# Four graph layers on one core: value products by tiles, a bias added behind the division, and a new order of steps

## The diff under test

The value products of both streams (`v`, `wo`, `h1`, `v2`, `v3`) and the two products of weights and values (`pv1`, `pv3`) become four steps each, one for each tile of 128 rows. Layer two's values are copied from PSUM without the bias, by ScalarE in place of VectorE, and the bias is added after the division by the softmax's sum (whose weights add up to one), in four passes in place of two. The statistics of layer two's normalisation get a step for each half (`half_stats`). The lists of PE, DVE, ACT and POOL have a new order; a `<` behind a step means that it works one batch further back.

```diff
     "PE": """
-        A.v.0 A.score0.0 A.score0.1 A.qk.2 A.qk.3 A.score0.2 A.score0.3 B.turn_norm.0 A.turn.0 A.score0.4 A.turn.1
-        B.sums2.0 A.score0.5 B.v2.0 B.factors.0 A.turn.2 A.score0.6 A.turn.3 A.score0.7 A.pv0.0 A.turn.4 A.score0.8
-        A.turn.5 A.score0.9 A.turn.6 A.score0.10 A.turn.7 A.score0.11 A.turn.8 A.score0.12 A.pv0.1 A.turn.9
-        A.score0.13 A.turn.10 A.score0.14 B.pv2.0 A.turn.11 A.score0.15 A.turn.12 B.pv2.1 A.score0.16 A.turn.13
-        A.score0.17 A.pv0.2 A.turn.14 A.score0.18 A.turn.15 B.pv2.2 A.score0.19 A.turn.16 A.score0.20 B.pv2.3
-        A.turn.17 A.score0.21 A.turn.18 A.out0.0 A.score0.22 A.turn.19 A.pv0.3 A.score0.23 A.turn.20 A.score0.24
-        B.pv2.4 A.turn.21 A.score0.25 A.turn.22 B.pv2.5 A.score0.26 A.turn.23 A.score0.27 A.pv0.4 B.pv2.6 A.turn.24
-        A.score0.28 A.turn.25 B.pv2.7 A.score0.29 A.turn.26 A.score0.30 A.pv0.5 A.turn.27 A.score0.31 A.turn.28
-        B.pv2.8 B.pv2.9 A.turn.29 A.turn.30 A.turn.31 A.out0.1 A.pv0.6 A.pv0.7 B.pv2.10 B.pv2.11 A.wo.0 B.out2.0
-        B.pv2.12 B.pv2.13 B.pv2.14 B.pv2.15 A.turn_norm.1 B.out2.1 A.h1.0 A.proj1.0 A.proj1.1 A.score1.0 A.score1.1
-        A.score1.2 A.turn.32 B.turn_norm.1 A.score1.3 A.turn.33 B.v3.0 A.turn_norm_next.0 A.turn.34 B.sums3.0
-        A.qk_next.0 A.qk_next.1 A.turn.35 B.masks_next.0 B.masks_next.1 A.pv1.0 B.masks_next.2 B.masks_next.3
-        B.pv3.0
+        A.v.0 B.masks_next.3< B.pv3.3< A.v.1 A.v.2 A.v.3 A.score0.0 A.score0.1 A.qk.2 A.qk.3 A.score0.2 A.score0.3
+        B.turn_norm.0 A.turn.0 A.score0.4 B.sums2.0 A.turn.1 A.score0.5 A.turn.2 B.v2.0 A.score0.6 A.turn.3
+        A.score0.7 B.v2.1 B.factors.0 B.v2.2 A.turn.4 B.v2.3 A.score0.8 A.turn.5 A.score0.9 A.pv0.0 A.turn.6
+        A.score0.10 A.turn.7 A.score0.11 A.turn.8 A.score0.12 A.turn.9 A.score0.13 A.pv0.1 A.turn.10 A.score0.14
+        A.turn.11 A.score0.15 A.turn.12 A.pv0.2 B.pv2.0 B.pv2.1 A.score0.16 A.turn.13 A.score0.17 B.pv2.2 A.turn.14
+        A.score0.18 A.turn.15 B.pv2.3 A.score0.19 A.turn.16 A.score0.20 B.pv2.4 A.pv0.3 A.turn.17 A.score0.21
+        A.turn.18 A.out0.0 A.score0.22 B.pv2.5 A.turn.19 A.score0.23 A.turn.20 B.pv2.6 A.score0.24 A.turn.21
+        A.score0.25 A.turn.22 A.score0.26 A.turn.23 A.pv0.4 A.score0.27 A.turn.24 A.score0.28 B.pv2.7 A.turn.25
+        A.score0.29 A.turn.26 A.pv0.5 A.score0.30 A.turn.27 A.score0.31 B.pv2.8 B.pv2.9 A.turn.28 A.turn.29
+        A.turn.30 A.turn.31 A.out0.1 A.pv0.6 A.pv0.7 B.pv2.10 B.pv2.11 A.wo.0 A.wo.1 A.wo.2 A.wo.3 B.out2.0 B.pv2.12
+        B.pv2.13 B.pv2.14 B.pv2.15 A.turn_norm.1 B.out2.1 A.h1.0 A.h1.1 A.h1.2 A.h1.3 A.proj1.0 A.proj1.1 A.score1.0
+        A.score1.1 A.score1.2 A.turn.32 B.turn_norm.1 A.score1.3 B.v3.0 B.v3.1 A.turn.33 A.turn_norm_next.0 B.v3.2
+        B.v3.3 A.turn.34 B.sums3.0 A.qk_next.0 A.qk_next.1 A.turn.35 B.masks_next.0 B.masks_next.1 A.pv1.0 A.pv1.1
+        A.pv1.2 A.pv1.3 B.pv3.0 B.masks_next.2 B.pv3.1 B.pv3.2
     """,
     "DVE": """
         B.stats.0 A.score0.0 A.score0.1 B.norm.0 A.qk.2 A.score0.2 A.qk.3 A.score0.3 B.turn_norm.0 A.score0.4
-        A.score0.5 B.sums2.0 B.factors.0 A.score0.6 A.score0.7 A.score0.8 A.score0.9 A.score0.10 B.weights2.0
-        B.weights2.1 A.score0.11 A.score0.12 B.weights2.2 B.weights2.3 A.score0.13 A.score0.14 B.weights2.4
-        A.score0.15 B.weights2.5 B.weights2.6 A.score0.16 A.score0.17 B.weights2.7 A.den0.0 A.score0.18 B.weights2.8
-        B.weights2.9 A.score0.19 B.weights2.10 A.score0.20 B.weights2.11 A.score0.21 B.weights2.12 A.score0.22
-        B.weights2.13 B.weights2.14 B.weights2.15 A.score0.23 A.score0.24 A.score0.25 A.halve0.0 A.score0.26
-        A.score0.27 B.weights2.16 B.weights2.17 A.score0.28 B.weights2.18 B.weights2.19 B.weights2.20 A.score0.29
-        A.score0.30 B.weights2.21 A.score0.31 B.weights2.22 B.weights2.23 A.den0.1 B.weights2.24 B.weights2.25
-        B.weights2.26 B.weights2.27 A.halve0.1 B.weights2.28 B.weights2.29 B.weights2.30 B.weights2.31 A.wo.0
-        A.stats.1 B.out2.0 A.norm.1 A.turn_norm.1 B.out2.1 A.h1.0 B.elu2.0 A.proj1.0 A.proj1.1 B.stats.1 A.score1.0
-        A.score1.1 B.norm.1 A.stats_next.0 B.turn_norm.1 A.score1.2 A.score1.3 A.norm_next.0 B.edge_sums3.0
-        B.edge_sums3.1 A.turn_norm_next.0 B.edge_sums3.2 B.edge_sums3.3 B.edges3.0 A.qk_next.0 A.qk_next.1
-        B.edges3.1 B.edges3.2 B.edges3.3 B.masks_next.0 B.masks_next.1 B.values3.0 B.values3.1 B.values3.2
-        B.values3.3 A.pv1.0 B.masks_next.2 B.masks_next.3 A.elu1.0 B.slope.0 B.slope.1 B.store.0 B.store.1
+        B.sums2.0 A.score0.5 A.score0.6 A.score0.7 B.factors.0 A.score0.8 A.score0.9 A.score0.10 A.score0.11
+        B.weights2.0 A.score0.12 A.score0.13 B.weights2.1 B.weights2.2 A.score0.14 B.weights2.3 B.weights2.4
+        B.weights2.5 A.score0.15 B.weights2.6 B.weights2.7 B.weights2.8 A.den0.0 A.score0.16 A.score0.17
+        B.weights2.9 A.score0.18 B.weights2.10 B.weights2.11 B.weights2.12 B.weights2.13 A.score0.19 A.score0.20
+        B.weights2.14 A.score0.21 B.weights2.15 A.score0.22 A.halve0.0 A.score0.23 A.score0.24 A.score0.25
+        B.weights2.16 A.score0.26 B.weights2.17 A.score0.27 A.score0.28 B.weights2.18 B.weights2.19 A.score0.29
+        B.weights2.20 B.weights2.21 A.score0.30 A.score0.31 B.weights2.22 B.weights2.23 A.den0.1 B.weights2.24
+        B.weights2.25 B.weights2.26 B.weights2.27 A.halve0.1 B.weights2.28 B.weights2.29 B.weights2.30 B.weights2.31
+        A.wo.0 A.wo.1 A.half_stats.0 A.half_stats.1 A.stats.1 B.out2.0 A.norm.1 A.stats_next.0 A.turn_norm.1
+        B.out2.1 B.elu2.0 B.stats.1 A.proj1.0 A.proj1.1 A.score1.0 B.norm.1 A.score1.1 A.norm_next.0 B.turn_norm.1
+        A.score1.2 A.score1.3 A.turn_norm_next.0 B.edge_sums3.0 B.edge_sums3.1 B.edge_sums3.2 B.edge_sums3.3
+        B.edges3.0 A.qk_next.0 A.qk_next.1 B.edges3.1 B.edges3.2 B.edges3.3 B.values3.0 B.values3.1 B.values3.2
+        B.values3.3 B.masks_next.0 B.masks_next.1 A.pv1.0 A.elu1.0 B.masks_next.2 B.masks_next.3 B.slope.0 B.slope.1
+        B.store.0 B.store.1
     """,
     "ACT": """
+        A.v.0 A.exp.0 A.qk.2 A.qk.3 B.turn_norm.0 A.exp.1 A.exp.2 A.turn.0 A.exp.3 A.turn.1 A.turn.2 A.exp.4
+        B.factors.0 A.turn.3 A.exp.5 A.turn.4 A.exp.6 A.exp.7 A.turn.5 A.exp.8 A.turn.6 A.turn.7 A.exp.9 A.turn.8
+        A.exp.10 A.turn.9 A.exp.11 A.exp.12 A.turn.10 A.turn.11 A.exp.13 A.exp.14 A.exp.15 A.turn.12 A.turn.13
...
+        A.turn.28 A.turn.29 A.turn.30 A.turn.31 A.out0.1 A.halve0.1 B.copy2.1 A.turn_norm.1 B.elu2.0 A.h1.0 A.h1.1
+        A.proj1.0 A.proj1.1 A.exp.32 A.turn.32 B.turn_norm.1 A.exp.33 A.exp.34 A.turn.33 A.turn_norm_next.0 A.exp.35
+        B.v3.0 A.turn.34 B.edge_sums3.0 B.edge_sums3.1 B.edge_sums3.2 A.qk_next.0 B.edge_sums3.3 A.qk_next.1
+        A.turn.35 B.edges3.0 B.edges3.1 B.edges3.2 B.edges3.3 A.elu1.0
     """,
...
-            def values(S, b, k, wh, wl, psum):
-
-                if psum is not wo_psum:
+            def values(S, b, k, t, wh, wl, psum):
+
+                if t == 0 and psum is not wo_psum:
                     lo_of(S, b, k)(0)
-                for t in range(NT):
-                    mm = three(S.pair[:, t * D:(t + 1) * D], cols(S.hT_hi, S.hT_lo, t * P, (t + 1) * P),
-                               cols(wh, wl, 0, D), "lhs", hi_of(S, b, k) if t == 0 else None,
-                               lo_of(S, b, k) if t == 0 else None)
-                    if t % (NT // 2) == NT // 2 - 1:
-                        mm.then_inc(psum.sem, 1)
+                mm = three(S.pair[:, t * D:(t + 1) * D], cols(S.hT_hi, S.hT_lo, t * P, (t + 1) * P),
+                           cols(wh, wl, 0, D), "lhs", hi_of(S, b, k) if t == 0 else None,
+                           lo_of(S, b, k) if t == 0 else None)
+                if t % (NT // 2) == NT // 2 - 1:
+                    mm.then_inc(psum.sem, 1)

...
-            def wo(b, s, k):
-                pe.wait_ge(rden_bc_ok.sem, rden_bc_ok.at(b, C))
-                values(A, b, 2, w_hi["Wo"], w_lo["Wo"], wo_psum)
-
-            def h1(b, s, k):
-                values(A, b, 3, w_hi["W1T"], w_lo["W1T"], h1_psum)
+            def wo(b, s, t):
+                if t == 0:
+                    pe.wait_ge(rden_bc_ok.sem, rden_bc_ok.at(b, C))
+                values(A, b, 2, t, w_hi["Wo"], w_lo["Wo"], wo_psum)
+
+            def h1(b, s, t):
+                values(A, b, 3, t, w_hi["W1T"], w_lo["W1T"], h1_psum)

...
-            def rows_product(S, weights, value, psum):
-
-                for i in range(NT):
-                    for j in range(NT):
-                        mm = pe.matmul(S.pair[:, i * D:(i + 1) * D], weights(i, j),
-                                       value[:, j, :], start=j == 0, stop=j == NT - 1)
-                    if i % (NT // 2) == NT // 2 - 1:
-                        mm.then_inc(psum.sem, 1)
-
-            def pv1(b, s, k):
-                pe.wait_ge(kept.sem, kept.at(b, BLOCKS))
-                if b == BATCH - 1:
-                    pe.wait_ge(masked.sem, masked.at(b, BLOCKS))
```

(129 more changed lines are left out.)

## The computation

```python
def _L0_gnn_ref(x, adj, Wq, Wk, Wv, Wo):      # 8 heads of 32
    q, k, v = heads(x @ Wq), heads(x @ Wk), heads(x @ Wv)
    scores = jnp.einsum('bhnd,bhmd->bhnm', q, k) / sqrt_dk
    attn = softmax(where(mask, scores, -inf))
    return relu(attn @ v) @ Wo
def _L1_gnn_ref(x, adjacency_matrix, W, b, attn):
    h = jnp.einsum('bni,oi->bno', x, W) + b
    ha = jnp.einsum('bmi,ij->bmj', h, attn)
    scores = where(adj == 0, -inf, jnp.einsum('bmj,bnj->bmn', ha, h))
    return elu(softmax(scores) @ h)
def _L2_gnn_ref(x, adj, W, a):                # 8 heads of 32, h = x @ W
    e = leaky_relu(s_i[:, :, None, :] + s_j[:, None, :, :], 0.2)
    return elu(softmax(where(adj, e, -inf)) @ h)
def _L3_gnn_ref(h, W, a, adj):                # Wh = h @ W, softmax over axis 1
    e = where(adj > 0, leaky(s_i[:, :, None] + s_j[:, None, :]), -9e15)
    return leaky(softmax(e, axis=1) @ Wh)
...
h = jnp.maximum(_layernorm(x, axis=-1), 0.0)
x = x + layer(h, ...)                         # four times
```

## The kernel as it stood

| what | before |
|---|---|
| median time | 1931.08 us (1925.26 to 1931.71) |
| profiled execution | 1931.1 us, span 1929.3 us |
| PE (TensorE matmuls) busy | 1720.0 us, 89% |
| DVE (VectorE) busy | 1538.4 us, 80% |
| ACT (ScalarE) busy | 1091.3 us, 57% |
| chain that ended last | PE 62%, DVE 20%, ACT 11%, issue 2% |
| granted TensorE clock, mean | 0.975 |

### One profiled run, no edit

The page is one execution under the profiler, slowest core; times in us unless marked ns, Lnnn a source line. Parts: engine busy times, 40 slices in busy tenths (PEclk is TensorE's granted clock), DMA queues, the critical chain, the costliest instruction groups (busy, mean ns, idle before and its releaser), DMA issues.

```text
span 1929.3 us, 38227 instructions
## 1 busy us (share of the span) xinstructions
PE 1720.0 (89%) x14304; PEld 1269.6 (66%) x14304; DVE 1538.4 (80%) x3751; ACT 1091.3 (57%) x2387; POOL 309.9 (16%) x445
## 2 busy tenths in 40 slices
PE   2678999999999999999999999999999999999854
PEld 2466676766768676676857677685767667676723
DVE  4355888888888888888898888888888888888764
ACT  0555658475665748565574846556484656658302
POOL 0202120211212011121202121121212112120000
PEclk8899999999999999999999999999999999999977
DMA  3304122231413223141322313141232314122010
GB/s 90 88 34 106 60 68 76 68 108 34 121 56 81 63 77 100 39 116 56 88 67 74 93 54 102 56 111 56 67 88 63 93 56 117 60 70 75 1 56 11
DMA packets 86518, 139.75 MB, mean 72 GB/s; under 512 B 20288, under 2 KB 30656, under 8 KB 86336
## 3 DMA queue, kind: packets, MB, share of 16 engines
q1 hardware_dynamic: 75584, 112.13, 20.7%
q0 software_dynamic: 10752, 25.18, 4.5%
HBM read 61.47 MB, written 8.65 MB: 36 GB/s over the span
## 4 chain that ended last, share of the span: by engine, by line
PE 62%; DVE 20%; ACT 11%; issue 2%; SPq 1%; DMA 1%; POOL 1%; DVEq 0%; ACTq 0%
PE A_ring L608 11%; PE B_bank L732 8%; PE A_ring L588 6%; PE A_ring L672 6%; PE B_pair L672 6%; PE A_sums L626 5%; ACT probs L798 4%; PE A_ring L467 3%; DVE B_probsT L1105 3%; PE A_ring L473 3%; PE A_ring L468 3%; ACT A_probsT L805 3%; DVE probs L979 2%; ACT B_probsT L854 2%; PE B_pair L517 2%
## 5 line engine op out<-in xcount | busy, mean ns | idle before, releaser
L798 ACT ACTIVATE probs<-probs,neg_max 128x512 f32<-128x512 f32 x576 | 412.1, 719 | 126.3 <-DVE neg_max L979 126.3
L979 DVE CUSTOM_DVE_ANT_0 probs<-A_ring,mask 128x512 f32<-128x512 f32 x576 | 386.0, 687 | 91.6 <-PE A_ring L588 87.9
L805 ACT ACTIVATE A_probsT<-A_ring 128x512 f32<-128x512 f32 x576 | 335.4, 595 | 69.9 <-PE A_ring L608 64.0
L1105 DVE SCALAR_TENSOR_TENSOR B_probsT<-r_all,gf,adjT 128x512 f32<-128x512 f32 x512 | 365.7, 756 | 9.5 <-DMA r_all<-r_rows 7.4
L608 PE MATMUL A_ring<-ident,probs 128*128 128x128 f32 x2304 | 349.0, 276 | 11.6 <-DVE neg_max L979 7.5
L608 PEld LDWEIGHTS A_ring<-ident,probs 128*128 128x128 f32 x2304 | 265.9, 141 | 123.9 <-ACT probs L798 53.5
L588 PE MATMUL A_ring<-k_stack,q_stack 128*128 128x512 f32 x512 | 242.5, 480 | 44.4 <-DMA k_stack<-qk_hi 12.1
L588 PEld LDWEIGHTS A_ring<-k_stack,q_stack 128*128 128x128 f32 x512 | 95.8, 190 | 126.7 <-issue 62.6
L732 PE MATMUL B_bank<-B_probsT,B_val 128*32 128x512 f32 x1024 | 137.8, 611 | 13.8 <-DVE B_probsT L1105 13.6
L626 PE MATMUL A_sums<-A_probsT,A_val 128*32 128x128 f32 x4096 | 135.0, 275 | 2.5 <-ACT A_probsT L805 2.5
L732 PE MATMUL B_bank<-B_probsT,gf 128*32 128x512 f32 x1024 | 136.3, 604 | 0.0
(11 more groups left out here) (192 smaller groups left out, 3295.6 us busy)
## 6 DMA issues: line engine op xcount, KB each, us to landing
r_all<-r_rows SPq DMA_DIRECT2D x128, 256.0 KB, 3.8
adj_in<-in_adj SPq DMA_DIRECT2D x32, 512.0 KB, 4.4
q_stack<-qk_hi SPq DMA_DIRECT2D x256, 64.0 KB, 2.5
k_stack<-qk_hi SPq DMA_DIRECT2D x256, 64.0 KB, 2.0
x_in<-in_x SPq DMA_DIRECT2D x16, 512.0 KB, 4.1
q_stack<-qk_lo POOLq DMA_DIRECT2D x128, 64.0 KB, 2.3
k_stack<-qk_lo POOLq DMA_DIRECT2D x128, 64.0 KB, 2.4
q_stack<-qk_lo SPq DMA_DIRECT2D x128, 64.0 KB, 2.0
```

What stands on the lines that cost most here:

```text
L798: act.activation(probs[:, k % RING, :], probs[:, k % RING, :], ACT.Exp, scale=-1.0, bias=neg_max[:, k:k + 1], accum_out=den[:, k:k + 1]).t ...
L805: act.activation(A.probsT[:, slot, :], bank, ACT.Copy).then_inc(kept.sem, 1)
L979: dve.tensor_tensor_reduce(out=probs[:, k % RING, :], in0=bank, in1=mask[s][:, t, :], scale=1.0, scalar=3e38, op0=ALU.add, op1=ALU.min, ac ...
L1105: last = dve.scalar_tensor_tensor(out=B.probsT[:, u % 2 * G + g, :], in0=r_all[:, g, :], scalar=gf[:, j, h:h + 1], in1=adjT[:, j, :], op0= ...
```

## On the chip

The edit saved 0.51% of the run time.

The kernel after the change takes 1918.66 us (median of 7 runs, 1917.29 to 1921.41), against 1931.08 us before. The kernel before now has 7 runs too, from 1925.26 to 1933.73 us. The ratio is 0.9949, with a 95% interval of 0.9935 to 0.9962: about 10 us less, 0.6 us for each of the 16 batches (the two medians alone lie 12.4 us apart). The forecast was 1928 us, between 1906 and 1952.

The account below looks back on a forecast made before the run. The prediction took TensorE's unchanged work as the bound, with only 5.8 us of waits per batch to win; +0.6 +0.6 -1.1 -0.2 gave -0.1 us per batch, times 16 some 2 us: 1928 us, between 1906 and 1952.

Parts of the forecast that it names:

- Only the 5.8 us per batch in which TensorE waits can be won.: Whole batch: TensorE's records cover 105.22 of 111 us and its work stays, so only its 5.8 us of waits can shrink.
- The weaving: Third layer's start: value products cut into four let scores pass between them, winning about 1.1 us of idle per batch.
- the 1.5 us wait: Second layer: TensorE's wait for the normalised tile, 1.5 us, stays because statistics still run after both halves.
- delay the second layer's scores by 0.6 us: Second layer: next batch's statistics fill VectorE's 1.4 us gap, value products begin 0.7 us later, scores 0.6 us later.
- The fear that x would arrive late: Slower side: x late for early statistics, interleaving winning half, both delays staying: +1.3 us per batch, 1952 us; slower by over 0.5%: 0.29.
- That delay: Second layer: scores begin 0.6 us later, counted as +0.6 us per batch, although their 1.1 us wait shrinks.
- 0.2 us won back in masking: Second layer: its masking is free earlier, counted as -0.2 us per batch.
- The batch boundary: Output product's last tile goes behind a value tile; VectorE ends about 0.6 us later and the next first scores wait.
- VectorE's relief of about 1.1 us: VectorE loses two passes (1.38 us) and divides in four smaller ones, netting roughly 1.1 us less per batch, mostly off the path.
- the new order spends the relief: VectorE: the roughly 1.1 us per batch freed by the moved passes is used up by the new order.
- the two delays: Second layer's later scores and the later batch boundary, +0.6 us per batch each.

## Looking back

### Why the prediction was right, and where it was not

The direction was forecast (1928 us from 1931.08, range 1906 to 1952), and the time is 1918.66 us, a ratio of 0.9949 (0.9935 to 0.9962). That the time lies in the range says little, as the range spans 46 us. The forecast gain was 2 to 3 us, about 10 us were measured, and a gain of over 0.5% was given no better chance (0.35) than a time within 0.5% (0.36).

The main cause is the one that the prediction named as the main gain: the third layer's value product, cut into tiles, lets score blocks of layer one pass between them, so that ScalarE and VectorE are fed. The early part of layer one, from its fifth to its thirteenth score block, fell from 15.15 to 14.22 us per batch. With the old order of layer one put back and all else left new, the kernel took 1928.15 us, a ratio of 1.0000 to the kernel before. With the tiles alone put side by side again it took 1943.93 us, and VectorE waited 2.85 us for a score in place of 0.69. With the new order of the early part and the old order in the rest of layer one it took 1923.71 us (0.9970), about 0.3 of the 0.5%; where the remaining 0.2% comes from is not shown.

The Trainium skill says in "Perfetto Trace Analysis", section "Optimization Strategy", that where the most-contended engine changes over time, interleaving the regimes may help. The traces agree: before, TensorE was busy for 3.00 of 3 us and ScalarE for 1.19, and 6 us later TensorE for 2.38 and ScalarE for 3.00; after, the same two slices had 3.00 and 2.29, and 2.75 and 2.93.

Point by point:

- **"Only the 5.8 us per batch in which TensorE waits can be won."** This premise failed. TensorE's visible waits were 209.3 us of the span before and 209.9 us after; its busy time fell from 1720.0 to 1709.7 us with the same matmuls. In the middle batches its waits rose from 6.12 to 6.35 us each and its busy time fell from 105.20 to 104.37 us. What the profile calls busy also depends on what stands next to what. One sign of it: grouping six of the narrow products in pairs, in the kernel before, cut busy time by 0.39 us per batch, though waits rose by 1.77 us at the same time. How the rest divides, and whether waits too short to show are in it, stays open.
- **The weaving wins about 1.1 us per batch.** Right in mechanism, and nearly in size: 0.93 us. In the size there is luck: it was reckoned from idle time, and only 0.56 us came out of the waits (0.91 to 0.35), 0.37 us out of busy time.
- **Both halves' statistics still come after both halves, so the 1.5 us wait stays.** Right: 1.4 us. Putting the next batch's statistics behind them was reckoned to delay the second layer's scores by 0.6 us; they come 0.60 us later. The fear that x would arrive late for these statistics did not come true: VectorE had no idle time before them.
- **That delay is mostly lost, with 0.2 us won back in masking.** Mis-sized, and this is the term that missed most. The stretch from the second layer's first scores to the fourth layer's sums fell by 0.67 us, of which 0.21 us is a wait for the masking that went, as forecast, and 0.46 us is busy time, so that the second layer as a whole cost nothing (21.23 to 21.16 us). With these statistics put at a later place, among the second layer's masks, the delay went, but the following stretch grew from 11.48 to 13.60 us and the kernel took 1937.41 us: there the work on VectorE cost more than in its gap of 1.4 us.
- **The batch boundary costs 0.6 us.** The direction was right, the size too large: from the start of the first score block to that of the fifth it took 5.85 for 5.60 us, and the stretch before it 24.26 for 24.22.
- **The late part of layer one was not in the sum at all.** By the traces it cost 0.25 us (waits 0.67 to 1.15, busy time 0.24 less).
- **VectorE's relief of about 1.1 us is off the path.** With the moved passes alone VectorE was busy for 1522.6 us in place of 1538.4, 1.0 us less per batch, and the kernel took 1927.29 us, 0.9992 of the kernel before. The prediction added that the new order spends the relief, and so it did, in a way that it did not foresee: with the new order and the old passes the kernel took 1970.76 us, as the second layer's scores then waited 3.2 us for VectorE, and in 12 of 14 batches the granted clock fell to 0.5 around the end of that wait. The relief is the condition of the new order. In the kernel after itself VectorE was busy for 1535.8 us, only 2.6 us less than before.

The terms measured: -0.93 + 0.25 in layer one, +0.25 + 0.04 at the boundary, -0.13 ahead of the second layer's transposes, +0.60 - 0.67 in the second layer, together -0.59 us per batch, times 16 about 9.4 us. The forecast of -0.1 had the two delays too large (boundary by 0.3, second layer by 0.5 us) and lacked the -0.13; against that the weaving was sized 0.2 us too large and the late part's 0.25 us was missing.

### What to carry to other kernels

Where several engines run one list each, look for the stretch in which one long uninterrupted step starves the others, and cut that step so that work for them passes between its pieces: an engine that is half idle in one slice and full in the next is the sign. Judge a new order by the lengths of stretches between fixed steps and not by visible waits, and follow each gain into the next stretch, as it may be handed back there (here 0.71 us won and 0.67 lost with the passes alone). A pass that is worth nothing by itself may still be what an order stands on, so try it both ways before leaving it out.

### What was not expected of the hardware

A wait came with a lower clock. With the new order and the old passes TensorE stood idle for 3.2 us per batch, and late in this wait or just behind it the granted clock fell to 0.5, the lower of its two levels (1.2 and 2.4 GHz), in 12 of 14 batches: the stretch that followed took 12.83 to 14.35 us there, and 11.48 us in the two batches where the clock stayed at 1.00. In the kernel after, where this wait is 0.7 us, the clock stayed at 1.00 from 174 to 1800 us.

Some passes of VectorE were slow, and only beside work of GpSimd. In the kernel after, 13 of the 64 passes that divide the fourth layer's values took about 0.93 us; all 13 ran while GpSimd made a mask, and none of the other 51, of about 0.35 us, did. In the kernel before, no such pass met a mask, and none was slow. One of them, with the two behind it:

```profile
929.10 1.38 POOL L419 TENSOR_SCALAR mask<-adj_in 128x1024 bf16<-128x1024 int32 x1
929.68 0.93 DVE L1163 TENSOR_SCALAR B_val<-B_val,rden 128x256 f32<-128x256 f32 x1
930.72 0.35 DVE L1163 TENSOR_SCALAR B_val<-B_val,rden 128x256 f32<-128x256 f32 x1
931.18 0.35 DVE L1163 TENSOR_SCALAR B_val<-B_val,rden 128x256 f32<-128x256 f32 x1
```

TensorE's busy time for the same 14304 matmuls changed by 10.3 us with their order. Part seems to go with changes between narrow products (128*32 weights) and full-width steps: in the kernel before, four pairs of narrow matmuls took 0.87 us followed by more of their kind, 1.00 us followed by a score or transposes. The other direction is less clear: four transposes took 0.53 us to the start of a narrow step and 0.42 us on average to a score, but 0.59 us to other full-width transposes (`out0`). With three narrow products per batch moved next to their like, in the kernel before, six changes fewer saved 0.39 us of busy time, 0.065 us for each, where these differences had promised 0.12.

The Trainium skill says in "TensorEngine Tiling (Array Packing)", section "Key Properties", that a change of the tiling mode drains TensorE. If the narrow products count as another mode, the traces agree in direction, with the 0.87 and 1.00 us beside it; a whole batch kept 0.065 us for each change.
